# Moving everything behind the router of a fused scan, expert and attention kernel by one slot

### Which function is being tuned?

```python
x = x + _L0_attn_a_ref(_layernorm(x), ...)   # conv of 4 taps, silu, softplus, scan over t with 16 states, gate by silu(z)
x = x + _L0_ffn_ref(_layernorm(x), ...)      # "first experts"
x = x + _L0_attn_b_ref(_layernorm(x), ...)   # "attention"
x = x + _L0_ffn_ref(_layernorm(x), ...)      # "second experts"

# scan
h = dA_t * h + dBx_t
y_t = jnp.einsum('bdn,bn->bd', h, C_t)
# experts
logits = tokens @ router_w.T
topk_vals, topk_idx = jax.lax.top_k(logits, TOP_K)
weights = jax.nn.softmax(topk_vals, axis=-1)
h = jax.nn.gelu(jnp.einsum('td,edf->etf', tokens, w1), approximate=False)
out_all = jnp.einsum('etf,efd->etd', h, w2)
output = jnp.sum(weights[:, :, None] * gathered, axis=1)
# attention
w = (x @ Wqkv.T).reshape(b, n, h, d).transpose(0, 2, 1, 3)
w_normed = w / jnp.maximum(jnp.sqrt(jnp.sum(w * w, axis=-2, keepdims=True)), EPS_NORM)
Pi = softmax(jnp.sum(w_normed * w_normed, axis=-1) * temp[None, :, :], axis=1)
Pi_norm = Pi / (jnp.sum(Pi, axis=-1, keepdims=True) + EPS_PI)
dots = jnp.einsum('bhn,bhnd->bhd', Pi_norm, w * w)
out = -(w * Pi[..., None]) * (1.0 / (1.0 + dots))[:, :, None, :]
return out.transpose(0, 2, 1, 3).reshape(b, n, dim) @ Wout.T + bout
```

### What was edited?

One group table now gives the slot of every group. First experts of batch `i - 1` stand in B3, A0, A1, A2. Second experts of batch `i - 3` stand in A3 of step `i - 1` and B0, B1, B2 of step `i`. The attention parts come one slot sooner in steps 2 to 8 (step 9 keeps its shift of three). The first router's logits go from unit 5 to unit 4 of B2, its top-2 from B3 to B2, its gates to the start of B3. The number of groups, of scan states and of DMAs is unchanged. The last group that keeps off `bc_bank` is still the one in A3 of step 7.

```diff
@@ -289,11 +289,26 @@
             skipped = H_SIDE if s >= H_SIDE and not has(i, 1) else 0
             return rows(i, 1) * H_SIDE + rows(i, 2) * A_SIDE + (s - skipped)
 
+        def slot_group(i, slot):
+
+            at = SLOTS.index(slot)
+            if slot == "A3":
+                return i + 1, 1, 0, has(i, 2)
+            if at < GROUPS - 1:
+                return i, 1, at + 1, has(i, 3)
+            return i, 0, at - (GROUPS - 1), has(i, 1)
+
+        group_order = {}
+        for i in range(NB + 3):
+            for slot in SLOTS:
+                if slot_group(i, slot)[3]:
+                    group_order[slot_group(i, slot)[:3]] = len(group_order)
+
         def group_use(i, f, g):
 
-            return rows(i, 1) * GROUPS + rows(i, 3) * GROUPS + (g + (GROUPS if f == 0 and has(i, 3) else 0))
-
-        LAST_BESIDE = group_use(NB - 1, 0, GROUPS - 1)
+            return group_order[(i, f, g)]
+
+        LAST_BESIDE = group_use(NB, 1, 0)
 
         def bank_of(i, f, g, u):
 
@@ -323,14 +338,9 @@
 
             return rows(i, 1) + rows(i, 2) + (has(i, 1) if f else 0)
 
-        def slot_group(i, slot):
-
-            f = 1 if slot[0] == "B" else 0
-            return f, int(slot[1]), has(i, 3 if f else 1)
-
         def attention_slot(i, s):
 
-            s += 3 * (i == NB + 1)
+            s += 3 if i == NB + 1 else 1
             return SLOTS[s] if s < len(SLOTS) else None
 
         def turned_tile(i, k):
@@ -464,13 +474,13 @@
             def step(q, i):
                 for s, slot in enumerate(SLOTS):
                     mslot = attention_slot(i, s)
-                    f, g, experts = slot_group(i, slot)
+                    e, f, g, experts = slot_group(i, slot)
                     for j in range(2):
                         if has(i, 0):
                             sum_states(i, q, 2 * s + j)
                         if experts:
-                            add_expert(i, f, g, 2 * j)
-                            add_expert(i, f, g, 2 * j + 1)
+                            add_expert(e, f, g, 2 * j)
+                            add_expert(e, f, g, 2 * j + 1)
                         if slot == "A1" and has(i, -1):
                             add_delta(i + 1, 1 - q, j)
                         if slot == "A2" and j == 1 and has(i, -1):
@@ -740,20 +750,20 @@
                 h, m, p = has(i, 1), has(i, 2), has(i, -1)
                 for s, slot in enumerate(SLOTS):
                     mslot = attention_slot(i, s)
-                    f, g, experts = slot_group(i, slot)
+                    e, f, g, experts = slot_group(i, slot)
 
                     if mslot == "A3" and m:
                         if not has(i, 0):
                             exp_ln_set()
                         route(i, 1)
-                    exps = (has(i, 0) or p or (h and slot in ("B1", "B3"))
+                    exps = (has(i, 0) or p or (h and slot in ("B1", "B2"))
                             or (m and mslot in ("B3", "A0", "A1")))
                     if experts:
                         nc.scalar.preload_act_table(ACT.Gelu)
                     for pair in range(4):
                         if experts:
-                            gelu(i, f, g, 2 * pair)
-                            gelu(i, f, g, 2 * pair + 1)
+                            gelu(e, f, g, 2 * pair)
+                            gelu(e, f, g, 2 * pair + 1)
                         among(q, i, slot, mslot, pair)
 
                     if slot == "B3" and p:
@@ -768,7 +778,7 @@
                         if mslot == "A2" and m:
                             norm_turned(i, LN_FFN2, 0)
                     if silus and experts:
-                        weigh_expert(i, f, g, 0)
+                        weigh_expert(e, f, g, 0)
                     for k in silus[early:]:
                         z_silu(i, q, k)
                     if silus and mslot == "A2" and m:
@@ -779,12 +789,10 @@
                         prep_rsqrt(i + 1)
                     if slot == "B1" and h:
                         norm_rsqrt(i, LN_FFN1)
-                    if slot == "B3" and h:
-                        route(i, 0)
                     if mslot == "B3" and m:
                         norm_rsqrt(i, LN_ATT)
                     if not silus and experts:
-                        weigh_expert(i, f, g, 0)
+                        weigh_expert(e, f, g, 0)
                     if slot == "A1" and p:
                         prep_soft(i + 1, 1 - q)
 
@@ -797,8 +805,8 @@
                             if not silus and mslot == "A2" and m:
                                 norm_turned(i, LN_FFN2, 0)
                             if experts:
-                                weigh_expert(i, f, g, 1)
-                                weigh_expert(i, f, g, 2)
+                                weigh_expert(e, f, g, 1)
+                                weigh_expert(e, f, g, 2)
                             if slot in ("B1", "B2") and p:
                                 keep_conv(i + 1, 1 - q, 0 if slot == "B1" else 2)
                             if not silus and mslot == "A2" and m:
@@ -808,9 +816,11 @@
                         if slot == "A2" and n % 2 == 1 and p:
                             sign_rest(i + 1, 1 - q)
                     if experts:
-                        weigh_expert(i, f, g, 3)
+                        weigh_expert(e, f, g, 3)
                     if slot == "A1" and p:
                         prep_log(i + 1, i)
+                    if slot == "B2" and h:
+                        route(i, 0)
                     if slot == "B1" and i == 0:
                         silu_set()
                         for k in range(DH * TH):
@@ -1147,15 +1157,15 @@
                         norm(a_step, xm, i, LN_FFN2)
                     if slot == "B1" and h:
                         norm_stats(h_step, xh)
-                    if slot == "A2" and p:
-                        prep_low(i + 1, q1, 0)
+                    if slot == "B3" and h:
+                        route_gates(h_step, i, 0)
                     if mslot == "A1" and m:
                         head_softmax(a_step, i)
                     if mslot == "A3" and m:
                         route_top(a_step, i, 1)
+                    if slot == "A2" and p:
+                        prep_low(i + 1, q1, 0)
                     state(scan, n0)
-                    if slot == "B3" and h:
-                        route_top(h_step, i, 0)
                     if slot == "A3" and p:
                         prep_low(i + 1, q1, 1)
                     state(times_b, n0 + 1)
@@ -1177,8 +1187,8 @@
                         prep_one(i + 1, q1)
                     if slot == "A3" and p:
                         prep_du(i + 1, q1)
-                    if slot == "B3" and h:
-                        route_gates(h_step, i, 0)
+                    if slot == "B2" and h:
+                        route_top(h_step, i, 0)
                     if mslot == "A1" and m:
                         add_attention(i, xm, 0)
                     state(times_b, n1 + 1)
@@ -1190,6 +1200,8 @@
                         add_attention(i, xm, 1)
                         norm_stats(a_step, xm)
                     if mslot == "B3" and m:
+                        if h:
+                            dve.wait_ge(side_full, side_use(i, S_TURN[LN_FFN1][TH - 1]) + 1)
                         norm(a_step, xm, i, LN_ATT)
                     if s + 1 < len(SLOTS):
                         opening(i, s + 1)
@@ -1418,7 +1430,7 @@
                         project(i, q1, unit - 6)
                     if slot == "B2" and unit in (0, 2):
                         turn_normed(i, LN_FFN1, unit // 2)
-                    if at == ("B2", 5):
+                    if at == ("B2", 4):
                         logits(i, 0)
                 if m:
                     if mslot == "A0" and unit in (0, 2):
@@ -1460,17 +1472,17 @@
                     pe.wait_ge(head_act, TH + 2 * DH * TH)
                 for s, slot in enumerate(SLOTS):
                     mslot = attention_slot(i, s)
-                    f, g, experts = slot_group(i, slot)
+                    e, f, g, experts = slot_group(i, slot)
                     for unit in range(8):
                         ahead = 8 * len(SLOTS) * i + 8 * s + unit + AHEAD
                         first = 0 if ahead == AHEAD else ahead
                         for use in range(first, min(ahead + 1, SPREADS)):
                             spread(use)
                         if experts and unit < 4:
-                            expert_in(i, f, g, 2 * unit)
-                            expert_in(i, f, g, 2 * unit + 1)
+                            expert_in(e, f, g, 2 * unit)
+                            expert_in(e, f, g, 2 * unit + 1)
                         if experts and unit >= 4:
-                            expert_out(i, f, g, unit - 4)
+                            expert_out(e, f, g, unit - 4)
                         chains(q, i, slot, mslot, unit)
 
```

### What did one profiled run look like?

One profiled execution on the slowest core, in us unless ns is written; L12 is line 12 of the kernel. 1 busy time (PEld: TensorE's weight loads), 2 busy tenths in 40 slices (PEclk: granted clock), 3 DMA queues, 4 the chain that ended last, 5 costly groups with the idle time before them and its releaser, 6 DMA issues.

```text
span 1874.1 us, 21262 instructions
## 1 busy us (share of the span) xinstructions
PE 1500.8 (80%) x7346; PEld 975.1 (52%) x7346; DVE 1526.9 (81%) x2216; ACT 1284.7 (69%) x2327; POOL 351.8 (19%) x420
## 2 busy tenths in 40 slices
PE   5454366856788899879888898879978887999998
PEld 2110133533455566546565566555655556777776
DVE  4999999889999889988999889988999999513130
ACT  3464436853677678866977788767978786686865
POOL 0001001210122112212222122212221222222222
PEclk9575577977799999989999999989999998999999
DMA  3357645974587568956797569957787886643344
GB/s 92 69 121 155 126 98 109 185 146 90 101 173 151 100 128 175 184 104 124 151 183 152 101 121 183 174 102 133 159 165 143 152 156 130 113 76 68 68 77 81
DMA packets 86698, 240.06 MB, mean 128 GB/s; under 512 B 7565, under 2 KB 34240, under 8 KB 67520
## 3 DMA queue, kind: packets, MB, share of 16 engines
q0 software_dynamic: 58320, 223.37, 62.7%
q1 hardware_dynamic: 28272, 15.34, 2.9%
HBM read 11.14 MB, written 4.19 MB: 8 GB/s over the span
## 4 chain that ended last, share of the span: by engine, by line
PE 43%; DVE 36%; issue 11%; DMA 7%; ACT 3%; POOL 0%; DVEq 0%; POOLq 0%; ACTq 0%
DVE hs L924 12%; PE ffn_bank L1355 10%; PE ffn_bank L1343 9%; DVE hs L914 7%; DVE hs L936 6%; DMA ypost<-hs 6%; PE prep_bank L1265 5%; PE bc_bank L1355 4%; PE bc_bank L1303 3%; PE side_bank L1315 2%; PE bc_bank L1343 2%; PE side_bank L1330 1%; PE prep_bank L1283 1%; DVE fn L966 1%; PE prep_bank L1273 1%
## 5 line engine op out<-in xcount | busy, mean ns | idle before, releaser
L924 DVE TENSOR_TENSOR_SCAN hs<-dA,hs 128x1024 f32<-128x1024 f32 x256 | 571.9, 2276 | 0.2
L1343 PE MATMUL ffn_bank<-fnT,w1s 128*128 128x512 f32 x928 | 476.7, 634 | 48.3 <-ACT hid L624 39.1
L1355 PEld LDWEIGHTS ffn_bank<-w2s,hid 128*128 128x128 f32 x3328 | 410.2, 194 | 30.9 <-issue 22.3
L1355 PE MATMUL ffn_bank<-w2s,hid 128*128 128x128 f32 x3328 | 411.0, 277 | 0.0
L1303 PE MATMUL bc_bank<-bcs,sel 96*128 96x512 bf16 x512 | 216.7, 431 | 231.9 <-DVE hs L914 191.7
L624 ACT ACTIVATE hid<-ffn_bank 128x512 f32<-128x512 f32 x464 | 267.7, 599 | 118.6 <-PE ffn_bank L1343 115.3
L616 ACT ACTIVATE wout_tmp<-ffn_bank,wt 128x128 f32<-128x128 f32 x832 | 237.0, 381 | 129.8 <-PE ffn_bank L1355 129.3
L451 POOL DMA_DIRECT2D ypost<-hs x128 | 109.7, 857 | 1144.4 <-DVE hs L936 1127.6
L936 DVE TENSOR_TENSOR hs<-hs,bc_bank 128x1024 f32<-128x1024 f32 x256 | 302.3, 1215 | 25.2 <-PE bc_bank L1303 23.9
L462 POOL DMA_DIRECT2D xres<-wout_tmp x256 | 242.1, 1065 | 365.9 <-ACT wout_tmp L616 328.3
L1343 PEld LDWEIGHTS ffn_bank<-fnT,w1s 128*128 128x128 f32 x928 | 182.9, 203 | 241.0 <-issue 149.4
(11 more groups left out here) (187 smaller groups left out, 1370.4 us busy)
## 6 DMA issues: line engine op xcount, KB each, us to landing
ypost<-hs POOLq DMA_DIRECT2D x128, 1024.0 KB, 7.1
xres<-wout_tmp POOLq DMA_DIRECT2D x256, 256.0 KB, 7.8
delta<-aux POOLq DMA_DIRECT2D x14, 1024.0 KB, 13.1
delta<-soft POOLq DMA_DIRECT2D x7, 1024.0 KB, 13.3
piX<-in_x SPq DMA_DIRECT2D x8, 512.0 KB, 4.4
xres<-in_x SPq DMA_DIRECT2D x8, 512.0 KB, 9.9
out<-xres SPq DMA_DIRECT2D x8, 512.0 KB, 7.0
w1s<-in_w SPq DMA_DIRECT2D x1, 1024.0 KB, 6.3
```

Source lines behind the costliest of these rows:

```text
L924: last = nc.vector.tensor_tensor_scan(h[:, dh, :], dA[j % 3][:, dh, :], h[:, dh, :], 0.0, ALU.mult, ALU.add)
L1343: nc.tensor.matmul(ffn_bank[bank][:, :], w1s[:, e, fc * P:(fc + 1) * P], fnT[f][:, th * BANK:(th + 1) * BANK], start=True, stop=True).then ...
L1355: last = nc.tensor.matmul(ffn_bank[bank][:, tb * C:(tb + 1) * C], hid[:, v, fc, tb * P:(tb + 1) * P], w2s[:, e, fc, :], start=(fc == 0), s ...
```

### How fast was the old version?

| what | value |
|---|---|
| time, median of three runs | 1879.09 us |
| profiled execution: its own time, its span | 1875.88 us, 1874.1 us |
| PE (TensorE matmul) busy | 1500.8 us, 80% |
| DVE busy | 1526.9 us, 81% |
| ACT busy | 1284.7 us, 69% |
| chain that ended last, by engine | PE 43%, DVE 36%, issue 11%, DMA 7%, ACT 3% |
| scan (L924), one of 256 | 2276 ns |
| state times B, times C (L914, L936), 256 of each | 1210 ns, 1215 ns |

### What was expected?

DVE and PE were taken to alternate as the limit while scans run, PE alone afterwards. From 1879 us: minus 8 for the tail, plus 1.5 for the extra group, minus 7 for balance gave 1865 us, range 1849 to 1883.

### Faster or slower?

New time over old: 1.0093, so slower.

The changed kernel is slower: 1893.64 us (median of four runs, 1892.32 to 1899.26) beside 1877.84 us for the kernel before (four runs). The ratio is 1.0093, 95% interval 1.0062 to 1.0125.

The account below looks back on a forecast made before the run.

Parts of the forecast that it names:

- the tail: Behind the last scans: one expert group fewer, 16.6 us removed, 9 us given back, so about 8 us gained.
- the extra expert group under the scans: While scans run: one more expert group fills a slot that DVE bounds, costing an estimated 1.5 us.
- the balance of the steps: Six steps with scans: top-2 work leaves slots where DVE has much to do, gaining 1 to 1.5 us each, 7 us.
- the first top-2 out of B3: First router's top-2, about 3.3 us, moves from B3, where DVE was the limit, into B2, where DVE has slack.
- the second top-2 out of A3: Second router's top-2 leaves A3, where DVE also computes `du` and statistics; no size of its own.
- the last batch's norm: Step 9: a group in B3 hid the turn of the second layernorm, about 0.9 us; now B3 holds no group.
- The stretch from the end of B2's group: Step 9, to the end of the logits: weighing, rsqrt, norm, two turns with copies and logits, estimated at 9 us.
- The stall behind the logits: Behind the last router's logits: top-2, a table load and gelu, 5.6 us, said to stay.
- The other side named in the prediction: B3's first scan waits for gates, 3 us in six steps, no balance gain: 1890 us; slower by over 0.5% given 0.13.

### Why was the prediction wrong?

The prediction was 1865 us: 8 us gained in the tail, 1.5 us lost to the extra expert group under the scans, 7 us gained by a better balance of the steps. Measured were 1893.6 us, beside 1877.8 for the kernel before. A step of the pipeline has eight slots, B0 to B3 and A0 to A3, each with two states of the scan.

**The main cause: DVE waits for ACT in front of the first scan of slot A2.** B and C of the next batch are split into three bfloat16 parts: ACT makes the high part, DVE the rest, ACT the middle part, DVE the low part, and this last one stands ahead of a scan. The attention's bulk, with its norm between DVE's two parts, filled A1 before and moved to A0. What came in its place is the router's top-2, and ACT makes its parts at nearly the same time within the slot as before (the high part 17.4 us after A1's first scan, before 16.7; the middle part at 27.3, before 27.8). So DVE, with less to do, stands 2.4 us before the rest and 3.3 us before the low part in each of steps 2 to 6, and 1.6 to 2.8 us more for the DMAs of `delta`. With the low part alone moved behind the scan the changed kernel took 1877.6 us instead of 1894.8, against 1878 to 1880 for the kernel before: 17 us, as much as the whole loss.

**The step that failed: the balance of the steps, 7 us gained.** The prediction took each slot as set by whichever of PE and DVE has more work, and reckoned with two moves alone: the first top-2 out of B3, where DVE was the limit, into slack of B2, and the second top-2 out of A3. Its sum put the attention's move from A1 to A0, and any wait between ACT and DVE, at nothing. A comparison of work can't see an exchange in which each engine's part is short and the waiting is for the other's place in its own order. Measured by the traces, the stretch with scans grew by 17.7 us in one profile of the change and by 22.6 in the other. DVE's work was unchanged (1527 us on both pages), and its waits for PE's spread rows did fall, from 28.1 to 10.7 us between 400 and 1400 us, but 34.1 us of new waits stood against them. By slot, in step 3: A0, which took the attention, grew from 22.8 to 28.3 us, and A1, which it left, stayed at 28.6 (29.8 before). Of the two moves that were reckoned with, B3 fell by 1.5 us (24.9 to 23.4), but B1 and B2 rose by 2.9 together (22.3 to 23.9, 25.4 to 26.7), so the slack in B2 was not there, and A3 took 25.6 us (25.2 before).

**Without that wait the balance still gained nothing.** With the low part moved, steps 3 to 6 took 826.9 us together (828.9 before); steps 2 and 7, in which PE has less to do, took 201.9 us (199.4) and, up to the last scan, 182.4 us (180.0). In step 2 B1 and B2, which got the attention's norm and the first top-2, rose from 40.7 us to 47.9, and B3 gives back 3.9 (24.9 to 21.0). In all the stretch with scans was 1.7 us longer than before (1547.3 and 1545.6 us), where 5.5 us less were forecast.

**The tail: 8 us gained, 2.8 measured.** One group fewer stands behind the scans, as said, and the last batch's norm is indeed no longer hidden. The stretch from the end of B2's group, over norm and turn, to the end of the router's logits was put at 9 us. In the trace of the change the attention's last add starts at 1816.56 us, the group's last products end at about 1818.2 (PE is busy 1.24 us behind 1817), and the logits end at 1830.47: 12.2 us, 3.2 more than estimated, and the next products are slow as well. By the chain of waits (start, length, what; L976 is the norm, L1335 the two turns, L1342 the logits, L1355 the next group's first products):

```profile
1816.56 0.70 DVE xres L1066
...
1821.03 2.15 DVE fn L976 x8
...
1823.22 1.13 PE side_bank L1335 x4
...
1825.12 1.10 PE side_bank L1335 x4
...
1826.89 3.58 PE side_bank L1342 x16
1830.47 4.14 PE ffn_bank L1355 x6
...
1837.19 1.72 PE ffn_bank L1355 x4
```

In the kernel before the same logits took 1.70 us and each of the two turns 0.44. The clock shows why they took 3.58, 1.13 and 1.10 here and the next six products 4.14 instead of 2.58, by busy time over three stretches of the change (start:end and length, busy us of PE, of its weight loads, of DVE, ACT and GpSimd, then the granted clock, the share of the DMA engines and GB/s):

```profile
1817.00:1823.00 6.00, 1.24 (x12) 1.05 (x10) 5.21 (x26) 1.56 (x6) 0.92 (x2) 1.00 0.52 90
1823.00:1831.00 8.00, 6.32 (x25) 5.35 (x26) 0.55 (x3) 2.48 (x3) 0.00 (x0) 0.50 0.21 66
1831.00:1835.00 4.00, 4.00 (x8) 1.69 (x7) 3.25 (x17) 1.11 (x2) 0.00 (x0) 0.71 0.00 0
```

PE was busy 1.24 of 6 us, and then ran at 0.50 of full speed, 1.2 GHz: 1.3 us lost in the turns, 1.9 in the logits and 1.6 in the products. The Trainium skill, "TensorE: Matmul & The Clock Gate", section "What's actually happening", has these two levels and says that an idle array falls back to the lower one; the trace agrees. In turns and logits that is as much as the 3.2 us by which the 9 were too few. The stall behind the logits, put at an unchanged 5.6 us, took 6.7 (1830.47 to 1837.19), since the slow products lie in it. That leaves 3.2 of the 7.6 us reckoned; the last 0.4 down to the measured 2.8 wasn't traced.

**The extra group under the scans: put at 1.5 us, not measured by itself.** Step 1 has four groups as before, one slot sooner, and took 182.4 us before and 181.4 after. The one more falls to step 2, which has five instead of four; step 2 took 199.4 and 205.2 us, but its growth stands in B1, B2 and A0, where the attention's parts and the first top-2 went, and its B3, which holds a group now and held none, fell from 24.9 to 21.0 us.

**The other side named in the prediction, 1890 us, was close in time, and right in half of its reason.** It had DVE's B1 and B2 gain the attention's norm and the balance gain nothing, which is what came. But its 18 us were to be waits of DVE for the exponential of the first router ahead of B3's first scan, and DVE's waits while scans run hold no such row. That the waits elsewhere added up to nearly as much is chance. With the first router put back into B3 the kernel took 1957.3 us, 62.5 us more than the change, and PE stood in B3 for the copy of the logits (22.6 us in five steps) and for the weighings (14.1); so this run doesn't price the gates' place.

**One theory fell on the way.** A ring through the second router (top-2, exponential, gelus, middle part, low part) was held for the cause. With ACT's exponential taken behind the gelus and the low part ahead of the top-2 the kernel took 1897.9 us, no better. With the second router back in A3 it took 1886.8 us, half of the loss, but the wait before the low part grew to 4.3 us, and the gain lies in step 2 (2.2 us) and in step 7 (3.5 us), which has no split; steps 3 to 6 took 838.0 us, 838.9 in the change run again. The exponential held ACT's middle part up by 2.2 us, and the top-2 kept DVE busy for 3.3 us; taking both away leaves DVE waiting longer.

**Left open:** whether the kernel before would gain from the same move of the low part; the move was measured only in the changed kernel. In the kernel before the low part waits 4.8 us once, in step 1, which has no attention, and in none of the later steps; taking a wait of that kind away brought step 1 only 0.8 us (181.4 to 180.6). Why the `delta` DMAs came late with the low part ahead of the scan, and no longer with it behind, was not followed instruction by instruction; that the two go together is what the traces show.

### What carries over to other kernels?

When a stage moves by a slot, list what stood between the halves of every exchange between two engines, not only how much work each slot has: the moved work may have been the cover. An instruction that needs the other engine's answer is better placed behind the longest independent instruction of its slot, here the scan, than ahead of it, where it waits; where nothing waits for long, as with the high part (0.8 us, no gain), there is nothing to win. A term for taking work out of the tail must be sized with the work that it used to hide, at the clock that TensorE has after an idle stretch (here 0.50 of full speed).

### What did the runs show that was not expected?

One vector instruction of 0.68 us, moved behind a scan of 4.47 us, was worth 17.2 us of 1895, because the wait before it stood in each of the five steps that have both attention and preparation; with it went most of the wait for the DMAs of `delta` (idle time before `du` 8.8 us between 400 and 1400 us, then 0.6). Taking work away from DVE in slot A1 did not shorten the slot, because ACT's parts of the exchange stayed where they were in it. The logits of the last router took 3.58 us at the granted clock 0.50 and 1.70 us at 1.00. The start of the kernel, whose code is the same in all runs, differed between profiles by up to 4.0 us (the first scan began between 59.7 and 63.7 us in the traces), so stretches were compared from the first scan on and not by spans alone.
